# Keeping a comparison's row of numbers in a PSUM bank: a graph network's first edge loop on one Trainium2 core

## The chip, the cores and the metric

The kernel runs on one core of a Trainium2 chip. The metric is the device time of one execution in microseconds. Engines are named as in the profile: PE is TensorE's matmul, PEld its weight load, DVE is VectorE, ACT is ScalarE, POOL is GpSimd, SP is SyncE; a q behind a name is the engine's sequencer.

## The reference

A graph has 12500 nodes with 128 features and 212500 directed edges `src -> dst`, sorted by `dst`; each edge has 128 attributes and one of 8 types. Two layers follow one another, each with a residual and a layer norm over the features:

```python
# layer 0: a relational layer
x_transformed = jnp.einsum('ni,rio->rno', x, weight)        # 8 products per node
messages = x_transformed[edge_type, dst]
out = jax.ops.segment_sum(messages, src, num_segments=N) + bias
x = layernorm(x + out)
# layer 1: an edge network and a node network
h = relu(group_norm(concat([x[src], edge_attr]) @ W1a + b1a))
h = relu(group_norm(h @ W1b + b1b))
agg = segment_mean(h, dst)
g = relu(group_norm(concat([x, agg]) @ W2a + b2a))
x = layernorm(x + g @ W2b + b2b)
```

All numbers are float32.

## The kernel before

There are four stages, each a block of its own that ends before the next begins. `phase_tables` sorts the edges by source and writes the table of the 8 products of each node to HBM (`y_table`). `phase_edges0` is the first loop over the edges, `phase_edges1` the second, `phase_nodes2` the node network.

Both loops go in groups of `QT` = 4 tiles of 128 edges, 416 groups in all, 1664 tiles. Each engine has its own program. Within a group, work is handed on by semaphores, and each engine's instructions run in the order written. `spans(eng, lag)` gives each engine steps over the groups in which a later piece of work runs some groups behind (`lag`), with rings of `DEEP` = 4 or `RING` = 2 buffers. The second loop is not touched by the change.

In the first loop (`windowed` is true for this graph), a group `q` goes so:

- ACT copies the 4 columns of row numbers of the group to `y_idx` (line 869). It waits until the gathers of group q - 4, which used the same buffer, have landed.
- POOL issues 4 indirect DMAs (line 738). Each gathers 128 rows of 512 bytes of `y_table` to `vals`, by the numbers in `y_idx`. It waits for `y_idx` and until PE is through with group q - 4.
- DVE makes the selection matrices `picks` (line 770): in one instruction, 4 tiles x 256 columns, it compares the row `k.iota` (0 to 255, the same for every tile and every partition) with the edge's source number `k.src_rel`, spread over the 256 columns. The result is 1 where they are equal and else 0. It makes `hot` in the same way for the second loop: line 774 compares the first 64 numbers of the row with `k.rel` (4 tiles x 64), line 776 compares a row `k.apart` with `k.step` (64). All inputs lie in SBUF.
- PE multiplies `vals` with `picks` (line 830), which adds each edge's message up in one of 256 columns, in PSUM (`ps_span`), two spans of 256 for each group. Ahead of this in each step it multiplies the edge attributes with a half of `W1a` (line 609); ACT copies the product out of PSUM (line 616), and SP stores it for the second loop.
- DVE adds both spans of group q - 2 to the sums `k.acc` in SBUF at a column read from a register (line 785). One input lies in PSUM, one in SBUF.
- SP loads attributes (line 598) and stores the products (602) and `hot` (700).
- Every fourth step, one tile of nodes whose sums are complete is normalised and multiplied (lines 621 to 689: PE, ACT, DVE and SP in turn).

DVE's order in a step is 770, 774, 776, 785 twice, then the node lines 639, 649 and 654. The second loop has indirect DMAs too (line 1027), and DVE instructions with two inputs in SBUF (lines 1171, 1190) and with one in PSUM and one in SBUF (line 1184).

PSUM has 8 banks of 512 float32 a partition. The first loop uses 7: `ps_span` 2, `ps_a` 2, `ps_node` 2, `ps_xa` 1.

Of the kernel before, what the change touches and what calls it, by code (L numbers as in the profile page):

```python
# [32 lines left out]
FP32, BF16, I32 = mybir.dt.float32, mybir.dt.bfloat16, mybir.dt.int32  # L33
ALU, ACT, AX = mybir.AluOpType, mybir.ActivationFunctionType, mybir.AxisListType

P = 128
# [10 lines left out]
QT = 4  # L47
# [7 lines left out]
WIDTH = 64  # L55
HOT = (QT + 1) * WIDTH
# [5 lines left out]
BANK = 512  # L62
# [4 lines left out]
SPAN = 256  # L67
# [26 lines left out]
def quads(eng, lag):  # L94

    for step, at in pipeline(eng, Q, lag, TURN):
        yield step % RING, at


def had(q, n):  # L100

    return q - n >= 0 if isinstance(q, int) else True


def uses(q, slot, each, ring=RING):

    return (q - slot) * (each // ring) + each
# [9 lines left out]
def spread(per_group, parts, k):  # L117

    return per_group.unsqueeze(2).broadcast_to((parts, per_group.shape[1], k))
# [389 lines left out]
def compare_keys(nc, keys_row, key_f, q, eq, s):  # L509

    for j in range(QT):
        last = nc.vector.tensor_scalar(eq[:, j, :], keys_row[:, j * P:(j + 1) * P], key_f[:, bass.ds(q * QT + j, 1)],
                                       None, ALU.is_equal)
    last.then_inc(s, 1)


def first_of_key(nc, dve, q, lower, eq, before, key_f, key_trash, dup, mixed, idx, found):

    nc.vector.tensor_tensor(before, eq, lower.unsqueeze(1).broadcast_to((P, QT, P)), ALU.mult).then_inc(found, 1)
    dve.wait_ge(found, q * 4 + 1)  # L520
    nc.vector.tensor_reduce(dup, before, AX.X, ALU.max).then_inc(found, 1)
    dve.wait_ge(found, q * 4 + 2)
    nc.vector.tensor_tensor(mixed, dup, key_trash[:, bass.ds(q * QT, QT)], ALU.mult).then_inc(found, 1)
    dve.wait_ge(found, q * 4 + 3)
    nc.vector.tensor_tensor(idx, mixed, key_f[:, bass.ds(q * QT, QT)], ALU.add).then_inc(found, 1)
# [11 lines left out]
def phase_edges0(nc, k):  # L537
# [5 lines left out]
    with ExitStack() as ctx:  # L543
        sb = lambda n, s, d: ctx.enter_context(nc.sbuf_tensor(n, s, d))
        sem = lambda n: ctx.enter_context(nc.semaphore(n))
        y_idx = sb("e0_y_idx", [P, DEEP, QT], I32)
        vals = sb("e0_vals", [P, DEEP, QT, C], FP32)
        picks = sb("e0_picks", [P, DEEP, QT, SPAN], FP32)
        hot = sb("e0_hot", [P, DEEP, HOT], FP32)
# [14 lines left out]
        ps_a = ctx.enter_context(nc.psum_tensor("e0_ps_a", [P, QT * H], FP32))  # L564
        ps_node = ctx.enter_context(nc.psum_tensor("e0_ps_node", [P, RING, BANK], FP32))
        ps_xa = ctx.enter_context(nc.psum_tensor("e0_ps_xa", [P, 2, H], FP32))
        ps = ps_span[:].rearrange("p r (j c) -> p r j c", c=C)
        ps_s, ps_t, ps_rows = ps_node[:, 0, 0:P], ps_node[:, 1, 0:P], ps_span[:, :, 0:P]
        y_ready, picks_ready, spans_ready, added_up = sem("e0_y_idx_ready"), sem("e0_picks"), sem("e0_spans"), sem("e0_added_up")
# [9 lines left out]
        a_ready, a_kept = sem("e0_a_ready"), sem("e0_a_kept")  # L579
        a_stored = [sem(f"e0_a_stored{i}") for i in range(DEEP)]  # L580
        hot_ready, hot_stored = sem("e0_hot_ready"), [sem(f"e0_hot_stored{i}") for i in range(DEEP)]
        node_ready, centred, squared, var_ready, sd_ready, reciprocal = (
            sem(f"e0_{n}") for n in ("node", "centred", "squared", "var", "sd", "reciprocal"))
        x1_ready, turned, xT_ready, xa_ready, xa_kept, x1_out, xa_out = (
# [5 lines left out]
        def tile_at(slot, at, lag):  # L590

            i = at(lag, DEEP) if slot == lag % DEEP else None
            return None if isinstance(i, int) and i >= Y_TILES else i
# [41 lines left out]
        def sum_squares(dve, i):  # L635
            dve.wait_ge(squared, i + 1)
            if had(i, 1):
                dve.wait_ge(sd_ready, i)
            nc.vector.tensor_reduce(ss[:], square[:], AX.X, ALU.add).then_inc(var_ready, 1)
# [7 lines left out]
        def scale_node(dve, i):  # L647
            dve.wait_ge(sd_ready, i + 1)
            nc.vector.reciprocal(rs[:], sd[:]).then_inc(reciprocal, 1)
            dve.wait_ge(reciprocal, i + 1)  # L650
            if had(i, 1):
                dve.wait_ge(turned, i)
                dve.wait_ge(x1_out, i * 16)
            nc.vector.tensor_scalar(x1[:], ps_s, rs[:, 0:1], None, ALU.mult).then_inc(x1_ready, 1)
# [108 lines left out]

        def vector_steps(dve, windowed):
            if windowed:
                for slot, at in spans(dve, SCALE):
                    if (q := at(0)) is not None:
                        if had(q, DEEP):
                            dve.wait_ge(spans_ready, q - (DEEP - 1))
                        nc.vector.tensor_tensor(picks[:, slot], k.iota[:].unsqueeze(1).broadcast_to((P, QT, SPAN)),  # L770
                                                spread(k.src_rel[:, bass.ds(q * QT, QT)], P, SPAN), ALU.is_equal).then_inc(picks_ready, 1)
                        if had(q, DEEP):
                            dve.wait_ge(hot_stored[slot], uses(q - DEEP, slot, 16, DEEP))
                        nc.vector.tensor_tensor(hot[:, slot, 0:QT * WIDTH].rearrange("p (j n) -> p j n", j=QT), k.iota[:, 0:WIDTH].unsqueeze(1).broadcast_to((P, QT, WIDTH)),
                                                spread(k.rel[:, bass.ds(q * QT, QT)], P, WIDTH), ALU.is_equal).then_inc(hot_ready, 1)
                        nc.vector.tensor_tensor(hot[:, slot, QT * WIDTH:HOT].unsqueeze(1), k.apart[:].unsqueeze(1), spread(k.step[:, bass.ds(q, 1)], P, WIDTH),
                                                ALU.is_equal).then_inc(hot_ready, 1)
                    if (q := at(SUM)) is not None:
                        firsts = [dve.value_load(k.src_first[0:1, bass.ds(q * PAIRS + j, 1)], min_val=0, max_val=NODES) for j in range(PAIRS)]
                        dve.wait_ge(spans_ready, q + 1)  # L780
                        for j in range(PAIRS):
                            if had(q, 1) or j > 0:
                                dve.wait_ge(added_up, q * PAIRS + j)
                            span = k.acc[:, bass.ds(firsts[j], SPAN)]
                            nc.vector.tensor_tensor(span, ps_span[:, at_slot(slot, SUM), j * SPAN:(j + 1) * SPAN], span, ALU.add).then_inc(added_up, 1)  # L785
                    if (i := tile_at(slot, at, VAR)) is not None:
                        sum_squares(dve, i)
                    if (i := tile_at(slot, at, SCALE)) is not None:
                        scale_node(dve, i)
                return  # L790
            for slot, at in quads(dve, KEYS):
                if (q := at(GATHER)) is not None:
                    s = at_slot(slot, GATHER)
                    if had(q, RING):
                        dve.wait_ge(gathered[s], uses(q - RING, s, 16 * QT))

                    nc.vector.scalar_tensor_tensor(out=y_idx[:, s, :], in0=k.dst_f[:, bass.ds(q * QT, QT)], scalar=float(R),
                                                   in1=k.type_i[:, bass.ds(q * QT, QT)], op0=ALU.mult, op1=ALU.add).then_inc(y_ready, 1)
                if (q := at(KEYS)) is not None:
                    s = at_slot(slot, KEYS)  # L800
                    dve.wait_ge(keys_in[s], uses(q, s, 16))
                    if had(q, RING):
                        dve.wait_ge(sum_ready, q - 1)
                    compare_keys(nc, keys[:, s, :], k.src_f, q, eq[:, s], eq_ready)
                    dve.wait_ge(eq_ready, q + 1)
                    if had(q, RING):
                        dve.wait_ge(added, (q - 1) * (16 * QT))
                    first_of_key(nc, dve, q, k.lower[:], eq[:, s], before[:], k.src_f, k.src_trash, dup[:], mixed[:],
                                 idx[:, s, :], found)
            for slot, at in pipeline(dve, Y_TILES, 0):  # L810
                t = at(0)
                dve.wait_ge(rows_turned, t + 1)
                nodes = k.acc[:, bass.ds(t * P, P)]
                nc.vector.tensor_tensor(nodes, ps_rows[:, slot, :], nodes, ALU.add).then_inc(rows_kept, 1)
            for slot, at in pipeline(dve, Y_TILES, 0):
                sum_squares(dve, at(0))
                scale_node(dve, at(0))
# [102 lines left out]
        @block.vector  # L920
        def _(dve):
            either(k, dve, vector_steps)
# [584 lines left out]
```

## Time and profile before

| | us |
|---|---|
| median of 3 runs | 5186.16 (5183.62 to 5208.49) |
| the profiled execution | 5186.69 |
| its span, first to last instruction | 5184.9 |

| engine | busy us | share of the span | instructions |
|---|---|---|---|
| PE | 4463.2 | 86% | 26637 |
| PEld | 3620.0 | 70% | 26637 |
| DVE | 3737.2 | 72% | 5575 |
| ACT | 2766.9 | 53% | 5406 |
| POOL | 3700.8 | 71% | 3523 |

The span is cut into 40 equal slices of 130 us below; each digit is a busy share in tenths. The tables stage fills the first two or three, the first loop the next 17, the second loop the 18 after those, the node stage the last one or two.

```profile
PE   6767777778877777877759999999999999999987
DVE  8854444444444444444539999999999999999969
ACT  3322222222222222222228888888888888888855
POOL 4637777777777777777757777777777777777710
PEclk8889999999999999999979999999999999999999
DMA  5466777767777777777757777777777777777744
```

The share of an engine is an average over stages with different limits. The mean granted clock of TensorE is 0.955.

### The profile page before, as it was taken

How to read it: one execution, taken by the hardware profiler on the slowest of the kernel's cores; microseconds unless marked ns; L12 is line 12 of the kernel's file. 1: busy time of each engine (PE TensorE's matmuls, PEld its weight loads, DVE VectorE, ACT ScalarE, POOL GpSimd, SP SyncE). 2: the span in 40 equal slices, each digit the busy share in tenths (PEclk: the TensorE clock that was granted, in tenths of full speed). 3: DMA queues.
4: the chain of work that ended last, by engine and by line, in shares of the span. 5: the costliest groups of instructions: out<-in, count | busy, mean ns of one | idle time of the engine just before them, and what ended most of it. 6: DMA issues, size and time to landing. Idle time of an engine off the chain costs nothing. (4 is left out here: it accounts for less than half of the span.)

```text
span 5184.9 us, 106510 instructions
## 1 busy us (share of the span) xinstructions
PE 4463.2 (86%) x26637; PEld 3620.0 (70%) x26637; DVE 3737.2 (72%) x5575; ACT 2766.9 (53%) x5406; POOL 3700.8 (71%) x3523
## 2 busy tenths in 40 slices
PE   6767777778877777877759999999999999999987
PEld 3345656556655566656638888888888888888866
DVE  8854444444444444444539999999999999999969
ACT  3322222222222222222228888888888888888855
POOL 4637777777777777777757777777777777777710
PEclk8889999999999999999979999999999999999999
DMA  5466777767777777777757777777777777777744
GB/s 215 163 224 221 222 230 232 237 222 239 239 230 231 238 229 243 235 232 231 244 180 218 230 231 230 228 227 230 230 230 228 228 230 230 230 229 227 230 149 157
DMA packets 597886, 1157.35 MB, mean 223 GB/s; under 512 B 162417, under 2 KB 335218, under 8 KB 597042
## 3 DMA queue, kind: packets, MB, share of 16 engines
q1 hardware_dynamic: 462114, 821.76, 48.0%
q0 software_dynamic: 134688, 328.18, 22.0%
q10 hardware_dynamic: 1008, 6.54, 0.3%
q8 instruction: 32, 0.52, 0.0%
q14 instruction: 44, 0.36, 0.0%
HBM read 759.57 MB, written 396.45 MB: 223 GB/s over the span
## 5 line engine op out<-in xcount | busy, mean ns | idle before, releaser
L738 POOL DMA_INDIRECT e_vals<-y_table,e_y_idx x1664 | 1789.9, 1076 | 521.4 <-issue 482.8
L1027 POOL DMA_INDIRECT e_xa<-xa_table,e_xa_idx x1664 | 1760.7, 1058 | 552.2 <-issue 494.4
L616 ACT COPY e_edge_a<-e_ps_a 128x1024 f32<-128x1024 f32 x416 | 421.0, 1012 | 1730.4 <-PE e_ps_a L609 1730.4
L830 PE MATMUL e_ps_span<-e_picks,e_vals 128*128 128x256 f32 x3328 | 899.1, 418 | 509.6 <-DMA e_vals<-y_table,e_y_idx 486.0
L830 PEld LDWEIGHTS e_ps_span<-e_picks,e_vals 128*128 128x128 f32 x3328 | 654.0, 204 | 718.1 <-issue 497.7
L785 DVE TENSOR_TENSOR acc<-e_ps_span,acc 128x256 f32 x832 | 353.6, 425 | 1070.1 <-PE e_ps_span L830 942.6
L609 PE MATMUL e_ps_a<-w1a_e,e_ea 128*128 128x256 f32 x3328 | 817.2, 390 | 15.5 <-DMA e_ea<-in_ea_T 15.5
L609 PEld LDWEIGHTS e_ps_a<-w1a_e,e_ea 128*128 128x128 f32 x3328 | 646.2, 199 | 147.8 <-issue 45.4
L1067 PE MATMUL e_psB<-w1b_c,e_hT 128*128 128x128 f32 x3328 | 688.1, 289 | 0.0
L1068 PE MATMUL e_psB<-w1b_c,e_hT 128*128 128x128 f32 x3328 | 645.4, 276 | 0.0
L1111 ACT ACTIVATE e_hT<-e_psT,gn1a 128x512 f32<-128x512 f32 x832 | 635.1, 763 | 3.6 <-PE e_psT L1042 3.3
L1067 PEld LDWEIGHTS e_psB<-w1b_c,e_hT 128*128 128x128 f32 x3328 | 504.7, 192 | 94.6 <-issue 94.6
L770 DVE TENSOR_TENSOR e_picks<-iota,src_rel 128x1024 f32<-128x1024 f32 x416 | 507.5, 1220 | 24.5 <-issue 24.4
L1171 DVE TENSOR_TENSOR e_a<-e_edge_a,e_xa 128x1024 f32<-128x1024 f32 x416 | 505.0, 1214 | 25.7 <-DMA e_xa<-xa_table,e_xa_idx 20.8
L1190 DVE TENSOR_TENSOR e_norm_a<-e_a,e_rs 128x1024 f32<-128x1024 f32 x416 | 518.1, 1245 | 0.1
L1068 PEld LDWEIGHTS e_psB<-w1b_c,e_hT 128*128 128x128 f32 x3328 | 507.1, 193 | 0.0
L1164 DVE TENSOR_REDUCE e_ss_a<-e_sq_a 128x32 f32<-128x1024 f32 x416 | 502.2, 1207 | 0.0
L1042 PE MATMUL e_psT<-eye,e_norm_a 128*128 128x128 f32 x3328 | 456.8, 281 | 42.8 <-DVE e_norm_a L1190 42.8
L1100 ACT ACTIVATE e_sq_a<-e_a 128x1024 f32<-128x1024 f32 x416 | 440.4, 1059 | 51.0 <-DVE e_a L1171 25.6
L1082 PE MATMUL e_psM<-e_h,e_hot 128*64 128x129 f32 x3328 | 457.9, 279 | 0.4 <-issue 0.4
L1042 PEld LDWEIGHTS e_psT<-eye,e_norm_a 128*128 128x128 f32 x3328 | 358.9, 141 | 116.7 <-issue 73.8
L1082 PEld LDWEIGHTS e_psM<-e_h,e_hot 128*64 128x64 f32 x3328 | 356.5, 136 | 50.5 <-issue 1.1
(208 smaller groups left out, 5787.6 us busy)
## 6 DMA issues: line engine op xcount, KB each, us to landing
edge_a<-e_edge_a SPq DMA_DIRECT2D x416, 512.0 KB
e_edge_a<-edge_a SPq DMA_DIRECT2D x416, 512.0 KB
e_ea<-in_ea_T SPq DMA_DIRECT2D x416, 256.0 KB, 3.0
hot<-e_hot SPq DMA_DIRECT2D x416, 160.0 KB
e_hot<-hot SPq DMA_DIRECT2D x416, 160.0 KB
y_table<-t_y SPq DMA_DIRECT2D x98, 512.0 KB, 2.8
e_vals<-y_table,e_y_idx POOLq DMA_INDIRECT x1664
e_xa<-xa_table,e_xa_idx POOLq DMA_INDIRECT x1664
```

The source lines that it names most:

```text
L609: last = nc.tensor.matmul(ps_a[:, j * H:(j + 1) * H], ea[:, slot, j * P:(j + 1) * P], k.w1a_e[:], start=True, stop=True)
L738: nc.gpsimd.indirect_dma_start(vals[:, slot, j, :], None, k.y.rearrange("n (r c) -> (n r) c", r=R), bass.IndirectOffsetOnAxis(ap=y_idx[:, ...
L770: nc.vector.tensor_tensor(picks[:, slot], k.iota[:].unsqueeze(1).broadcast_to((P, QT, SPAN)), spread(k.src_rel[:, bass.ds(q * QT, QT)], P, ...
L830: last = nc.tensor.matmul(ps_span[:, slot % RING, half * SPAN:(half + 1) * SPAN], vals[:, slot, j, :], picks[:, slot, j, :], start=j % PAI ...
L1027: nc.gpsimd.indirect_dma_start(xa[:, s, j, :], None, k.xa, bass.IndirectOffsetOnAxis(ap=xa_idx[:, s, j:j + 1], axis=0)).then_inc(gathered[ ...
L1042: last = nc.tensor.transpose(psT[:, half, j, :], norm_a[:, s, j * H + half * P:j * H + (half + 1) * P], k.eye[:])
L1067: nc.tensor.matmul(psB[:, s, j, :], hT[:, s, 0, j, :], k.w1b_c[:, 0, :], start=False, stop=False)
L1068: last = nc.tensor.matmul(psB[:, s, j, :], hT[:, s, 1, j, :], k.w1b_c[:, 1, :], start=False, stop=j == QT - 1)
L1082: last = nc.tensor.matmul(psM[0:WIDTH, 0:SW], hot[:, of, j * WIDTH:(j + 1) * WIDTH], h[:, s, j, :], start=j == 0, stop=j == QT - 1 and not ...
L1111: nc.scalar.activation(flat(hT[:, s, half]), flat(psT[:, half]), ACT.Relu, bias=k.gn1a[:, 1, half:half + 1], scale=k.gn1a[:, 0, half:half ...
L1171: nc.vector.tensor_tensor(a[:, s, :], edge_a[:, s, :], xa[:, s].rearrange("p j h -> p (j h)"), ALU.add).then_inc(S["a"], 1)
L1190: nc.vector.tensor_tensor(groups(norm_a[:, s, :], QT * G), groups(a[:, at_slot(slot, GN_A, DEEP), :], QT * G), spread(rs[:, slot % RING, 0 ...
```

## The change

A fifth PSUM tensor, `e0_ps_iota`, takes the eighth PSUM bank of the first loop. Ahead of the loop DVE copies the row `k.iota` (256 numbers) and the row `k.apart` (64) into it and waits for both copies. In the loop, the three comparisons read their first input from this bank in place of SBUF; the second input stays in SBUF. Their number, shapes, outputs, order and waits are as before.

```diff
         ps_xa = ctx.enter_context(nc.psum_tensor("e0_ps_xa", [P, 2, H], FP32))
+        ps_iota = ctx.enter_context(nc.psum_tensor("e0_ps_iota", [P, BANK], FP32))
...
+        iota_ready = sem("e0_iota")
...
         def vector_steps(dve, windowed):
             if windowed:
+                nc.vector.tensor_copy(ps_iota[:, 0:SPAN], k.iota[:]).then_inc(iota_ready, 1)
+                nc.vector.tensor_copy(ps_iota[:, SPAN:SPAN + WIDTH], k.apart[:]).then_inc(iota_ready, 1)
+                dve.wait_ge(iota_ready, 2)
                 for slot, at in spans(dve, SCALE):
...
-                        nc.vector.tensor_tensor(picks[:, slot], k.iota[:].unsqueeze(1).broadcast_to((P, QT, SPAN)),
+                        nc.vector.tensor_tensor(picks[:, slot], ps_iota[:, 0:SPAN].unsqueeze(1).broadcast_to((P, QT, SPAN)),
                                                 spread(k.src_rel[:, bass.ds(q * QT, QT)], P, SPAN), ALU.is_equal).then_inc(picks_ready, 1)
...
-                        nc.vector.tensor_tensor(hot[:, slot, 0:QT * WIDTH].rearrange("p (j n) -> p j n", j=QT), k.iota[:, 0:WIDTH].unsqueeze(1).broadcast_to((P, QT, WIDTH)),
+                        nc.vector.tensor_tensor(hot[:, slot, 0:QT * WIDTH].rearrange("p (j n) -> p j n", j=QT), ps_iota[:, 0:WIDTH].unsqueeze(1).broadcast_to((P, QT, WIDTH)),
...
-                        nc.vector.tensor_tensor(hot[:, slot, QT * WIDTH:HOT].unsqueeze(1), k.apart[:].unsqueeze(1), spread(k.step[:, bass.ds(q, 1)], P, WIDTH),
+                        nc.vector.tensor_tensor(hot[:, slot, QT * WIDTH:HOT].unsqueeze(1), ps_iota[:, SPAN:SPAN + WIDTH].unsqueeze(1), spread(k.step[:, bass.ds(q, 1)], P, WIDTH),
```

## Rows read from the trace of the kernel before

**Rows 1.** Windows: stretch, length, busy us per engine, PEclk, DMA share, GB/s

```profile
340.70:2637.50 2296.80, 1788.83 (x7186) 1382.86 (x7184) 1094.92 (x2343) 570.18 (x1289) 1789.87 (x1664) 0.94 0.72 233
...
2700.00:5050.00 2350.00, 2310.35 (x18100) 2016.43 (x18101) 2232.27 (x2577) 1982.87 (x3785) 1747.21 (x1652) 0.99 0.74 224
```

**Rows 2.** Groups by line: out<-in, shapes, count | busy us, mean ns | idle before, releasers

```profile
L738 POOL DMA_INDIRECT e_vals<-y_table,e_y_idx x1664 | 1789.9, 1076 | 521.4 <-issue 482.8
...
L830 PE MATMUL e_ps_span<-e_picks,e_vals 128*128 128x256 f32 x3328 | 899.1, 418 | 509.6 <-DMA e_vals<-y_table,e_y_idx 486.0
...
L785 DVE TENSOR_TENSOR acc<-e_ps_span,acc 128x256 f32 x832 | 353.6, 425 | 1070.1 <-PE e_ps_span L830 942.6
...
L770 DVE TENSOR_TENSOR e_picks<-iota,src_rel 128x1024 f32<-128x1024 f32 x416 | 507.5, 1220 | 24.5 <-issue 24.4
...
L774 DVE TENSOR_TENSOR e_hot<-iota,rel 128x256 f32<-128x256 f32 x416 | 175.9, 423 | 112.8 <-DMA hot<-e_hot 111.7
...
L776 DVE TENSOR_TENSOR e_hot<-apart,step 128x64 f32<-128x64 f32 x416 | 90.9, 219 | 0.0
```

**Rows 3.** One tile's instructions: ns min/median/max, first and last start in us

```profile
L830 PE MATMUL e_ps_span<-e_picks,e_vals x3328: 378/380/796, 351.5 to 2644.1; 128*128 128x256 f32 x196
L738 POOL DMA_INDIRECT e_vals<-y_table,e_y_idx x1664: 947/952/2002, 340.7 to 2636.6; - x185
...
L770 DVE TENSOR_TENSOR e_picks<-iota,src_rel x416: 1211/1216/1296, 331.4 to 2628.0; 128x1024 f32<-128x1024 f32 x139
```

**Rows 4.** Timeline, first loop: start us, us, engine, line, what [idle before, releaser]

```profile
1603.28 0.95 POOL L738 DMA_INDIRECT e_vals<-y_table,e_y_idx  x1 [0.30 <-issue]
1603.30 0.99 DVE L785 TENSOR_TENSOR acc<-e_ps_span,acc 128x256 f32 x2 [2.66 <-PE e_ps_span L830]
...
1604.40 1.22 DVE L770 TENSOR_TENSOR e_picks<-iota,src_rel 128x1024 f32<-128x1024 f32 x1
1604.54 1.91 POOL L738 DMA_INDIRECT e_vals<-y_table,e_y_idx  x1 [0.30 <-issue]
...
1605.87 0.22 DVE L776 TENSOR_TENSOR e_hot<-apart,step 128x64 f32<-128x64 f32 x1
...
1607.40 0.18 ACT L869 COPY e_y_idx<-y_rows 128x4 int32 x1
...
1609.61 1.22 DVE L770 TENSOR_TENSOR e_picks<-iota,src_rel 128x1024 f32<-128x1024 f32 x1
...
1610.52 1.14 POOL L738 DMA_INDIRECT e_vals<-y_table,e_y_idx  x1 [0.30 <-issue]
...
1615.71 0.95 POOL L738 DMA_INDIRECT e_vals<-y_table,e_y_idx  x1 [0.30 <-issue]
```

**Rows 5.** Timeline of POOL, first loop's start and end

```profile
355.95 0.95 POOL L738 DMA_INDIRECT e_vals<-y_table,e_y_idx  x1 [0.30 <-issue]
357.20 1.18 POOL L738 DMA_INDIRECT e_vals<-y_table,e_y_idx  x1 [0.30 <-issue]
...
2627.02 0.95 POOL L738 DMA_INDIRECT e_vals<-y_table,e_y_idx  x1 [0.30 <-issue]
2628.28 1.72 POOL L738 DMA_INDIRECT e_vals<-y_table,e_y_idx  x1 [0.30 <-issue]
```

**Rows 6.** Timeline of DVE and of POOL in the second loop

```profile
3501.25 1.21 DVE L1171 TENSOR_TENSOR e_a<-e_edge_a,e_xa 128x1024 f32<-128x1024 f32 x1
...
3502.07 1.21 POOL L1027 DMA_INDIRECT e_xa<-xa_table,e_xa_idx  x1 [0.30 <-issue]
...
3503.11 0.69 DVE L1184 TENSOR_TENSOR e_norm_b<-e_psB,e_rs 128x512 f32<-128x512 f32 x1
...
3503.59 0.95 POOL L1027 DMA_INDIRECT e_xa<-xa_table,e_xa_idx  x1 [0.30 <-issue]
```

**Rows 7.** The page's slices: GB/s moved in each fortieth of the span

```profile
GB/s 215 163 224 221 222 230 232 237 222 239 239 230 231 238 229 243 235 232 231 244 180 218 230 231 230 228 227 230 230 230 228 228 230 230 230 229 227 230 149 157
```

## The prediction

> **What bounds the kernel now.** I read the windows view first. The first loop over the edges runs from 340.7 to 2637.5 us, 2296.8 us of the 5184.9 us span. In it PE works 1788.8 us, DVE 1094.9, ACT 570.2 and POOL 1789.9 [rows 1]. No engine is full by this count, and the first and fourth differ by 1 us, so the busy times alone do not name the limit. The groups by line do. POOL has only one kind of work here, the 1664 gathers of line 738: busy 1789.9 us at a mean of 1076 ns, idle before them 521.4 us, of which 482.8 us is "issue", that is, waiting for nothing that the profile shows [rows 2]. 1789.9 + 521.4 = 2311.3 us is the whole loop and 14.5 us ahead of its first gather. In the timeline the idle time is the same 0.30 us ahead of each gather [rows 4, 5]. So POOL issues gathers back to back: (521.4 - 14.5) / 1663 = 305 ns between two, a pitch of 1076 + 305 = 1381 ns, and 1664 of these are 2298 us: the loop runs at POOL's pace. What the others do idles: DVE stands idle for 1070.1 us ahead of line 785, 942.6 of them for PE, and PE waits 486.0 us at line 830 for gathers to land [rows 2].
>
> The chain that ended last is of little use here, since it follows the end of the node stage only; each loop has to be read in its own window.
>
> Then the question is why a gather takes 1076 ns. Its shortest is 947 and its median 952 ns, its longest 2002 [rows 3]: more than half of them take one fixed time, and the mean comes from a tail. The timeline shows where the tail lies. The gather at 1603.28 starts together with the two additions of line 785 and takes 0.95. The gather at 1604.54 starts while the comparison of line 770 (from 1604.40) runs; lines 774 and 776 follow it without a gap until 1606.09, and the gather takes 1.91, ending 0.36 after them. The gather at 1610.52 starts inside the comparison that runs from 1609.61 to 1610.83 and takes 1.14 [rows 4]. Over the whole loop, 280 gathers have an addition of line 785 running 50 ns after their start, from the one at 355.95 to the one at 2627.02, and none takes over 1.0 us. 508 have one of the comparisons 770, 774, 776 running at that point, from 357.20 to 2628.28, and 384 of these take over 1.0 us [rows 5].
>
> What tells these two kinds of DVE work apart? Not the operation: all four lines are tensor_tensor. Lines 770, 774 and 776 read both inputs in SBUF (the row of numbers and the indices); line 785 reads one in PSUM and one in SBUF [rows 2]. That PSUM input is the first operand and the SBUF input the second, just what the change gives to the comparisons. The second loop has the same pair. The gather at 3502.07 starts inside line 1171, which reads e_edge_a and e_xa, both in SBUF, and takes 1.21. The gather at 3503.59 starts inside line 1184, whose inputs are e_psB in PSUM and e_rs in SBUF, and takes 0.95 [rows 6]. So a gather that begins while DVE reads two SBUF inputs is held until DVE is through, and one beside a PSUM and an SBUF input is not.
>
> The Trainium skill, page "SBUF — State Buffer", section "Who interferes with whom", says that a DVE instruction with two SBUF inputs takes the read interface that it shares with GpSimd and contends with a GpSimd instruction that reads SBUF, while one with at most one SBUF input stays off it. The same section speaks against this change too: it infers that generating DMA descriptors needs the write interface, so that a tensor_tensor does not hold up a POOL-issued DMA at all. By the one reading the change frees the gathers, by the other the time stays 5186.7 us. The rows disagree with the second: 1.91 and 1.14 us against 0.95 beside line 785 [rows 4].
>
> **The change part by part.** *The comparisons' first input moves to PSUM.* It takes the tail off the gathers: 1664 x 0.952 = 1584.1 us in place of 1789.9 [rows 2, 3], which is 205.8 us less. All of it is on the path, because POOL never rests for more than its 0.3 us except at the start. No other DVE work of the loop has two SBUF inputs: lines 639, 649 and 654 are a reduction, a reciprocal and a scaling with one tensor input each.
>
> *The comparisons' own length.* The trace before has no comparison with a PSUM input and none that reads one PSUM row again and again. The nearest rows are line 774 (256 elements, both SBUF, 423 ns) and line 785 (256 elements, PSUM and SBUF, 425 ns) [rows 2]. The lower bound is 0: I see no reason for a gain, since the length goes by elements. For the upper I allow twice the present 1220 + 423 + 219 = 1862 ns in a group of four tiles. I take 0, as the two rows are the same shape. Either end costs nothing in time: DVE works 1094.9 / 416 = 2.63 us a group, and the new pitch of a group is (1584.1 + 521.4 - 14.5) / 416 = 5.03 us, which leaves 2.4 us.
>
> *Two copies and a wait ahead of the loop.* 256 and 64 elements; by lines 774 and 776 at most 423 + 219 = 642 ns, once. Behind the wait on DVE stand the first comparison (331.4) and all after it; PE takes the first comparison's result at 351.5 and POOL's first gather waits for ACT, at 340.7 [rows 3]. The cover is 15 us; without it the cost would be 0.7 us. So 0.
>
> *What becomes late next.* With POOL at 5.03 us a group, PE's 1788.8 / 416 = 4.30 us make it 86% busy, still below. The ring of four buffers lets POOL run ahead: the indices for the group whose first gather starts at 1615.71 were written at 1607.58, 8.1 us before [rows 4]. This wait goes round once in four groups, so a pitch shorter by 0.5 us takes 2 us of those 8. Transfers carry 233 GB/s at a DMA share of 0.72 [rows 1]; at the new pitch that would be 233 x 2296.8 / 2091 = 256 GB/s at a share of 0.79. The highest slice of the whole run stands at 244 GB/s [rows 7], so this is the one place where the new pace is outside what the trace shows. I take 0 for it and keep the bound for the range.
>
> *The rest.* The first loop's tail, the second loop and the node stage run the same instructions. The second loop's comparisons are precomputed; its own instructions with two SBUF inputs stay. There PE works 2310.4 of 2350 us [rows 1], so the gathers held there set nothing.
>
> **The sum.** 5186.7 us (the profiled execution; its span is 5184.9) - 205.8 + 0 + 0 = 4980.9 us. That execution lies 0.5 us over the median of 5186.2, so I take 4981.
>
> **The rivals.**
> *A. Full release, as summed:* 4981 us. The few waits of POOL for ACT and PE may grow by some us, and the exact length of a free gather is uncertain by 1 or 2 ns (3 us in all), so 4970 to 4998.
> *B. Partial release: the transfers cannot follow.* If the loop's bytes, 233 GB/s x 2296.8 us = 535 MB, can go no faster than the 244 GB/s of the best slice [rows 7], the loop takes 2193 us, 103.5 less than now: 5083 us. For it: the gathers are small packets, and PE already waits for them 486.0 us. Against: the share is only 0.72, and that wait is there because the gathers are issued late.
> *C. Nothing moves:* 5187 us. Either the hold comes from the second operand's place in the instruction or from DVE's activity as such. Against: line 785 has its second operand in SBUF as well and holds nothing, 280 times. This is also where the skill's inference on the write interface leads.
> *D. Slower: comparisons from PSUM become the bound.* If reading one PSUM row four times over while PE writes other banks went at a third of the speed, the three comparisons would take 5.6 us a group and DVE 2.63 + 3.7 = 6.35; 416 x 6.35 = 2642 us, 345 more than now: 5532 us. It decides from the point where DVE's 2.63 us pass 5.52, the present pitch, so at 1.86 + 2.89 = 4.75 us of comparisons, 2.55 times their length. Against it is line 785, which reads PSUM beside the same PE writes at 425 ns.
>
> **How the numbers follow.** A 0.84, B 0.09, C 0.05, D 0.02. The predicted time is A's, 4981. A alone holds 84%, so the range needs little of the others, but the open cost of the transfers belongs in it in part: 4965 to 5040. A measurement of this kernel can tell about 0.5% (26 us) from no change. Faster by more: A and B, 0.93. Same: C, 0.05. Slower: D, 0.02.
>
> **What would show it.** In the changed kernel line 738 must have a mean near 952 ns, with its longest close to its median; the gathers of line 1027, which nothing touches, keep their mean near 1058. The window of the first loop must be near 2091 us, and the second's length unchanged. Lines 770, 774 and 776 must stay at 1220, 423 and 219 ns within a few per cent. PE's wait at line 830 for landing gathers should fall from 486.0 to about 280 us. If the mean at line 738 falls but POOL's idle time rises with ACT or PE as its releaser, B is right; if the mean stays at 1076 ns, C; if the comparisons grow past 4.75 us a group, D. Wrong would also be a second loop that runs otherwise: its length depends on nothing that I changed in the sum.

## The result, and the profile after

The changed kernel takes 4979.97 us (median of 4 runs, 4975.99 to 4981.64) against 5186.93 us before (4 runs): a ratio of 0.9591, 95% interval 0.9565 to 0.9618, 207 us less. The forecast was 4981.

The windows view of the changed kernel shows where it came from. The first row is the whole first loop, the second a stretch of the second loop as long as that of [rows 1]. Columns are stretch, length, busy us of PE, PEld, DVE, ACT and POOL, granted clock, DMA share and GB/s.

```profile
338.30:2428.40 2090.10, 1723.55 (x7179) 1333.82 (x7178) 1092.69 (x2343) 568.98 (x1287) 1583.20 (x1664) 0.97 0.79 256
2490.00:4840.00 2350.00, 2309.51 (x18088) 2014.80 (x18089) 2229.60 (x2570) 1980.73 (x3782) 1751.28 (x1651) 0.99 0.74 224
```

The first loop takes 2090.1 us where it took 2296.8 [rows 1], 206.7 us less. POOL's busy time fell from 1789.9 to 1583.2 us, 206.7 us less as well. DVE worked 1092.7 us where it had worked 1094.9. The second loop shows the same busy shares as before.

The groups by line of the changed kernel (lines have moved by two to five: 738 is now 740, 770, 774 and 776 are 775, 779 and 781, 785 is 790, 830 is 835, 1027 is 1032):

```profile
L1032 POOL DMA_INDIRECT e_xa<-xa_table,e_xa_idx x1664 | 1764.7, 1061 | 551.4 <-issue 491.7
L740 POOL DMA_INDIRECT e_vals<-y_table,e_y_idx x1664 | 1583.2, 951 | 521.4 <-issue 457.7
...
L835 PE MATMUL e_ps_span<-e_picks,e_vals 128*128 128x256 f32 x3328 | 858.0, 403 | 366.6 <-DMA e_vals<-y_table,e_y_idx 332.9
...
L611 PE MATMUL e_ps_a<-w1a_e,e_ea 128*128 128x256 f32 x3328 | 800.4, 384 | 15.5 <-DMA e_ea<-in_ea_T 15.5
...
L775 DVE TENSOR_TENSOR e_picks<-e_ps_iota,src_rel 128x1024 f32<-128x1024 f32 x416 | 506.4, 1217 | 16.9 <-issue 16.9
...
L779 DVE TENSOR_TENSOR e_hot<-e_ps_iota,rel 128x256 f32<-128x256 f32 x416 | 174.6, 420 | 116.8 <-DMA hot<-e_hot 115.1
L781 DVE TENSOR_TENSOR e_hot<-e_ps_iota,step 128x64 f32<-128x64 f32 x416 | 89.5, 215 | 0.0
```

A gather takes 951 ns where it took 1076 [rows 2], and POOL's idle time is 521.4 us in both. The comparisons are as long as before, within 4 ns. The gathers of the second loop take 1061 ns on average, against 1058 before.

One line's instructions, shortest, median and longest in ns, changed kernel; then the timeline of POOL and of DVE:

```profile
L740 POOL DMA_INDIRECT e_vals<-y_table,e_y_idx x1664: 947/952/1100, 338.3 to 2427.4; - x185
```

```profile
1618.46 0.95 POOL L740 DMA_INDIRECT e_vals<-y_table,e_y_idx  x1 [0.30 <-issue]
...
1622.23 0.95 POOL L740 DMA_INDIRECT e_vals<-y_table,e_y_idx  x1 [0.30 <-issue]
...
1617.38 1.21 DVE L775 TENSOR_TENSOR e_picks<-e_ps_iota,src_rel 128x1024 f32<-128x1024 f32 x1
...
1621.98 1.23 DVE L775 TENSOR_TENSOR e_picks<-e_ps_iota,src_rel 128x1024 f32<-128x1024 f32 x1 [0.19 <-issue]
```

The tail is gone: the longest gather is 1100 ns, the very first, and not 2002 [rows 3]. The gather at 1622.23 starts 0.25 us into a comparison of 1.23 us and takes 0.95. The one at 1604.54 in [rows 4] started 0.14 us into the same comparison and took 1.91.

The slices of the page, GB/s:

```profile
GB/s 209 171 224 241 245 253 259 258 258 258 257 257 258 255 256 259 261 259 259 200 217 222 224 230 230 229 230 228 230 227 230 230 230 230 228 229 227 230 147 151
```

The slices of the first loop hold 241 to 261 GB/s once it is under way; the highest of before was 244 [rows 7].

### The profile page after: what moved, and what is told of

Same layout as the page of the kernel before. It is cut to its first block and busy times, and to the rows that moved or that the text cites. A ratio compares the mean times of both kernels' runs of the same rounds, so it can differ in the third digit from the quotient of the medians.

```text
span 4979.4 us, 106512 instructions
## 1 busy us (share of the span) xinstructions
PE 4403.7 (88%) x26637; PEld 3572.6 (72%) x26637; DVE 3735.7 (75%) x5577; ACT 2767.1 (56%) x5406; POOL 3498.5 (70%) x3523
## 5 line engine op out<-in xcount | busy, mean ns | idle before, releaser
L1032 POOL DMA_INDIRECT e_xa<-xa_table,e_xa_idx x1664 | 1764.7, 1061 | 551.4 <-issue 491.7
L740 POOL DMA_INDIRECT e_vals<-y_table,e_y_idx x1664 | 1583.2, 951 | 521.4 <-issue 457.7
L835 PE MATMUL e_ps_span<-e_picks,e_vals 128*128 128x256 f32 x3328 | 858.0, 403 | 366.6 <-DMA e_vals<-y_table,e_y_idx 332.9
L835 PEld LDWEIGHTS e_ps_span<-e_picks,e_vals 128*128 128x128 f32 x3328 | 627.8, 197 | 572.1 <-issue 316.6
L611 PE MATMUL e_ps_a<-w1a_e,e_ea 128*128 128x256 f32 x3328 | 800.4, 384 | 15.5 <-DMA e_ea<-in_ea_T 15.5
L611 PEld LDWEIGHTS e_ps_a<-w1a_e,e_ea 128*128 128x128 f32 x3328 | 631.6, 194 | 141.4 <-issue 44.6
L775 DVE TENSOR_TENSOR e_picks<-e_ps_iota,src_rel 128x1024 f32<-128x1024 f32 x416 | 506.4, 1217 | 16.9 <-issue 16.9
L1195 DVE TENSOR_TENSOR e_norm_a<-e_a,e_rs 128x1024 f32<-128x1024 f32 x416 | 518.6, 1247 | 0.1
L1105 ACT ACTIVATE e_sq_a<-e_a 128x1024 f32<-128x1024 f32 x416 | 440.3, 1058 | 50.0 <-issue 25.4
```

The source lines that it names most:

```text
L611: last = nc.tensor.matmul(ps_a[:, j * H:(j + 1) * H], ea[:, slot, j * P:(j + 1) * P], k.w1a_e[:], start=True, stop=True)
L740: nc.gpsimd.indirect_dma_start(vals[:, slot, j, :], None, k.y.rearrange("n (r c) -> (n r) c", r=R), bass.IndirectOffsetOnAxis(ap=y_idx[:, ...
L775: nc.vector.tensor_tensor(picks[:, slot], ps_iota[:, 0:SPAN].unsqueeze(1).broadcast_to((P, QT, SPAN)), spread(k.src_rel[:, bass.ds(q * QT, ...
L835: last = nc.tensor.matmul(ps_span[:, slot % RING, half * SPAN:(half + 1) * SPAN], vals[:, slot, j, :], picks[:, slot, j, :], start=j % PAI ...
L1032: nc.gpsimd.indirect_dma_start(xa[:, s, j, :], None, k.xa, bass.IndirectOffsetOnAxis(ap=xa_idx[:, s, j:j + 1], axis=0)).then_inc(gathered[ ...
L1195: nc.vector.tensor_tensor(groups(norm_a[:, s, :], QT * G), groups(a[:, at_slot(slot, GN_A, DEEP), :], QT * G), spread(rs[:, slot % RING, 0 ...
```

## The experiments

Theory 1: POOL's pace sets the first loop, and a gather that starts while DVE runs an instruction with two inputs in SBUF is held until that instruction ends. Its rivals: another property of the comparisons holds the gathers (the first input's place, their number, a row shared with other work), DVE's load as such, or a limit right behind POOL that the change happens not to touch. All edits are to the changed kernel. The ratios are to the kernel before, timed again beside each group of runs: 5190.79 us for the first four runs, 5192.57 for the next four, 5189.15 for the last four.

**The inputs in the other order.**

```diff
-nc.vector.tensor_tensor(picks[:, slot], ps_iota..., spread(k.src_rel...), ALU.is_equal)
+nc.vector.tensor_tensor(picks[:, slot], spread(k.src_rel...), ps_iota..., ALU.is_equal)
```

(and so for the other two)

> The changed kernel with the two inputs of the three comparisons in the other order: the indices in SBUF first, the row in PSUM second. Theory 1 (a gather is held by a DVE instruction that has two SBUF inputs, whatever their order): no comparison holds a gather, the gathers keep a mean of 951 ns, time 4980 us. Rival (what holds a gather is an SBUF operand in the first place, which line 785 and the changed comparisons don't have): all gathers held as before, mean near 1076 ns, 5187 us. Rival (the second place in SBUF): it says the same as theory 1 here, but it falls already with the changed kernel, whose second inputs are in SBUF.

Measured: 4980.25 us, ratio 0.9595 (0.9575 to 0.9615). A gather takes 952 ns. The order of the inputs doesn't matter, so an SBUF operand in the first place is not what holds a gather.

**Only the large comparison in PSUM.**

```diff
-...ps_iota[:, 0:WIDTH]...   (256 elements)
+...k.iota[:, 0:WIDTH]...
-ps_iota[:, SPAN:SPAN + WIDTH]...   (64 elements)
+k.apart[:]...
```

> The changed kernel, but only the comparison of 1024 elements (line 770 of the kernel before) reads its row from PSUM; those of 256 and 64 elements read both inputs in SBUF. Before, 329 gathers that started in the large comparison were over 1.0 us and carried 196 us over 952 ns, 55 that started in the one of 256 elements 9.8 us, none in the one of 64. Theory 1: 196 of the 206 us come back, 4981 + 11 = 4992 us, mean of a gather 958 ns. Rival (each of the three holds alike, by number and not by length): two of three stay, 5118 us.

Measured: 4986.17 us, ratio 0.9605 (0.9584 to 0.9625); a gather takes 958 ns, POOL's busy time is 11 us over the changed kernel's. The rival by number said 5118 us and is out by 130 us.

**Only the two small ones in PSUM.**

```diff
-...ps_iota[:, 0:SPAN]...   (1024 elements)
+...k.iota[:]...
```

> The mirror of the last: only the comparisons of 256 and 64 elements read their row from PSUM, the one of 1024 reads both inputs in SBUF. Theory 1: 10 us of the 206 come back, 5177 us, mean of a gather 1070 ns. Rival (by number): two of three come back, 5050 us.

Measured: 5171.32 us, ratio 0.997 (0.9956 to 0.9984); a gather takes 1065 ns. POOL's busy time is 17.9 us less than before, where 10 us had been expected; the rival said 137 us. So nearly all of the gain sits in the one instruction of 1.22 us. The rows of the last two runs:

```profile
L740 POOL DMA_INDIRECT e_vals<-y_table,e_y_idx x1664 | 1594.3, 958 | 521.4 <-issue 457.6
```

```profile
L740 POOL DMA_INDIRECT e_vals<-y_table,e_y_idx x1664 | 1772.0, 1065 | 521.3 <-issue 482.4
```

**A copy of the row, but in SBUF.**

```diff
-ps_iota = ctx.enter_context(nc.psum_tensor("e0_ps_iota", [P, BANK], FP32))
+ps_iota = ctx.enter_context(nc.sbuf_tensor("e0_ps_iota", [P, BANK], FP32))
```

> The changed kernel, but the copy of the row lies in another SBUF buffer and not in PSUM; the same instructions otherwise. Theory 1: nothing is gained, 5187 us, mean of a gather 1076 ns. Rival (the gain comes from the row having a buffer of its own, away from what others use, or from the wait ahead of the loop): 4980 us.

Measured: 5183.23 us, ratio 0.9984 (0.9971 to 0.9998); a gather takes 1069 ns:

```profile
L740 POOL DMA_INDIRECT e_vals<-y_table,e_y_idx x1664 | 1778.4, 1069 | 521.3 <-issue 481.2
```

It has every instruction of the changed kernel and at most some 8 us of its 207. POOL's busy time is 11.5 us less than before. What counts is the memory that the row lies in.

**One more comparison of 1024 elements a group, with its row in PSUM or in SBUF.**

```diff
+nc.vector.tensor_tensor(spare[:], ps_iota[:, 0:SPAN]..., spread(k.src_rel...), ALU.is_equal)   # or k.iota[:]
```

> The changed kernel with one more comparison of 1024 elements a group on DVE, behind the other three; it writes a buffer that nobody reads, and its row comes from PSUM. DVE's work goes from 2.63 to 3.85 us of a 5.02 us group. Theory 1: no gather is held, DVE stays below POOL, 4980 us. Rival (DVE's load as such, or its late additions, would set the loop): over 5050 us.

> The same as the last, but the added comparison reads its row in SBUF. DVE's work is the same to the nanosecond. Theory 1: gathers that start in the added comparison are held until 825 ns after its end, as before by the large one, which cost 196 us: 5175 us. Rival: as the run with the row in PSUM, whatever that shows.

Measured: 4983.68 us (ratio 0.9601, 0.9566 to 0.9637) with the row in PSUM, 5144.24 us (0.9908, 0.9873 to 0.9944) with the row in SBUF. The added instruction is line 786 in both. The row in PSUM first, then the row in SBUF:

```profile
L741 POOL DMA_INDIRECT e_vals<-y_table,e_y_idx x1664 | 1582.7, 951 | 521.4 <-issue 454.2 <-ACT e_y_idx L879 46.0 <-PE e_ps_span L840 21.3
...
L786 DVE TENSOR_TENSOR e_spare<-e_ps_iota,src_rel 128x1024 f32<-128x1024 f32 x416 | 504.5, 1213 | 0.0
```

```profile
L786 DVE TENSOR_TENSOR e_spare<-iota,src_rel 128x1024 f32<-128x1024 f32 x416 | 506.0, 1216 | 0.0
...
L741 POOL DMA_INDIRECT e_vals<-y_table,e_y_idx x1664 | 1750.1, 1052 | 521.4 <-issue 471.0 <-ACT e_y_idx L879 36.8 <-PE e_ps_span L840 13.7
```

The two kernels' added work differs by 1.5 us in all and their median time by 160.6 us. In the two profiled executions the time differs by 171.6 us (5154.75 and 4983.18) and POOL's busy time by 1750.1 - 1582.7 = 167.4 us. This is the hold alone, with nothing else changed. The size was off by 31 us (5175 expected). The added instruction holds fewer gathers than line 770 did, and for less time: 309 gathers of this trace run beside it and take over 1.0 us, 166.6 us over 952 ns in all, where the expectation counted 329 and 196 us at line 770. The timeline of the kernel with the row in SBUF shows the hold being made:

```profile
1501.64 1.22 DVE L786 TENSOR_TENSOR e_spare<-iota,src_rel 128x1024 f32<-128x1024 f32 x1
1502.51 1.17 POOL L741 DMA_INDIRECT e_vals<-y_table,e_y_idx  x1 [0.30 <-issue]
...
1506.34 1.22 DVE L786 TENSOR_TENSOR e_spare<-iota,src_rel 128x1024 f32<-128x1024 f32 x1
1506.49 1.89 POOL L741 DMA_INDIRECT e_vals<-y_table,e_y_idx  x1 [0.30 <-issue]
```

Line 786 ends at 1502.86 and at 1507.56, the gathers at 1503.68 and 1508.38: both 0.82 us after it.

**The comparison as four tensor_scalar instructions, with the row in SBUF or in PSUM.**

```diff
-nc.vector.tensor_tensor(picks[:, slot], ps_iota..., spread(k.src_rel...), ALU.is_equal)
+for j in range(QT):
+    last = nc.vector.tensor_scalar(picks[:, slot, j, :], k.iota[:], k.src_rel[:, bass.ds(q * QT + j, 1)], None, ALU.is_equal)   # or ps_iota[:, 0:SPAN]
```

> The changed kernel, but the comparison of 4 x 256 elements is made by four tensor_scalar instructions of 256, which read the row in SBUF and the edge's number as a scalar pointer: one tensor input, in SBUF. Theory 1 in its narrow form (only a second tensor input takes what the gather needs): no hold, gathers at 951 ns, 4980 us. Rival: a copy-like instruction with all its operands in SBUF runs at twice the rate (about 0.25 us each in place of 0.42, by the row of 256 elements), uses both ports, and holds gathers too; being short, each holds little: (0.13 us squared / 2) / 1.3 us x 4 x 416, some 10 to 30 us, 4990 to 5010 us. The Trainium skill, SBUF - State Buffer, Who interferes with whom, says of such two-port instructions that they and GpSimd block each other fully.

> The same four tensor_scalar instructions with the row in PSUM. Both readings: one element a cycle, about 0.42 us each, no hold, 4980 us. It is the control for the run with the row in SBUF.

Measured: 4990.14 us (ratio 0.9616, 0.9581 to 0.9652) with the row in SBUF, 4980.44 us (0.9591, 0.9556 to 0.9627) in PSUM. The instructions' lengths, row in SBUF, then row in PSUM:

```profile
L776 DVE TENSOR_SCALAR e_picks<-iota,src_rel x1664: 332/345/585, 333.6 to 2434.5; 128x256 f32<-128x256 f32 x185
```

```profile
L776 DVE TENSOR_SCALAR e_picks<-e_ps_iota,src_rel x1664: 471/475/485, 331.8 to 2425.1; 128x256 f32<-128x256 f32 x185
```

POOL's gathers, in the same order:

```profile
L740 POOL DMA_INDIRECT e_vals<-y_table,e_y_idx x1664 | 1589.6, 955 | 521.5 <-issue 460.3
```

```profile
L740 POOL DMA_INDIRECT e_vals<-y_table,e_y_idx x1664 | 1583.2, 951 | 521.3 <-issue 460.8
```

With the row in SBUF the instruction is shorter, a median of 345 against 475 ns (about 250 and 420 were expected), but its longest is 585 where the one in PSUM never passes 485. Some gathers are held too: 62 take over 1.0 us where the control has one, and POOL's busy time is 6.4 us more than in the control. The gather at 390.43 us starts 0.15 us into such an instruction and ends 0.82 us after it. So an instruction with a single tensor input in SBUF can hold a gather, here one that runs at the higher rate, and DVE's own instruction then varies. The narrow form of theory 1 is out; the rival's lower bound, 4990, is what came. The edge's number, which the instruction reads as a scalar, lies in SBUF in both runs; whether it takes part in the hold was not tried apart. The Trainium skill, page "SBUF — State Buffer", section "Who interferes with whom", counts tensor_scalar among the instructions that can run in a two-port mode, and says that whichever of DVE and GpSimd takes the shared pair first blocks the other for a whole instruction. It lets DVE instructions with at most one SBUF input go free only outside that mode, a condition that the prediction left out. The trace agrees as far as it goes: 345 against 475 ns for the rate, 955 against 951 ns on POOL's side, and 585 ns at most on DVE's.

**DVE loaded to its limit: two and three more comparisons with rows in PSUM.**

```diff
+# twice, or three times; each waits for the one before, which writes the same buffer
+nc.vector.tensor_tensor(spare[:], ps_iota[:, 0:SPAN]..., spread(k.src_rel...), ALU.is_equal)
```

> The changed kernel with two more comparisons of 1024 elements a group on DVE, rows in PSUM, results read by nobody. It tries rival D's point of decision: DVE's work is 2.63 + 2 x 1.22 = 5.07 us a group, just over POOL's 5.02, without any hold. Theory (DVE sets the loop once its work passes the pace, and its waits come on top, since it can't fill them): 5000 us at least, by 0.3 us of waits a group 5125 us. Rival (DVE far from any limit, or the waits hide): 4980 us.

> Three more such comparisons: DVE's work is 6.29 us a group, past the kernel before's pace of 5.52. Theory: the loop goes by DVE, 416 x (6.29 - 5.02) = 528 us longer than the changed kernel, 5508 us, and more by what DVE waits; no gather is held.

Measured: 5335.3 us (ratio 1.0286, 1.0266 to 1.0306) and 5822.52 us (1.1222, 1.1195 to 1.1249). POOL's gathers, two more, then three more:

```profile
L741 POOL DMA_INDIRECT e_vals<-y_table,e_y_idx x1664: 946/952/1101, 340.2 to 2777.8; - x185
```

```profile
L741 POOL DMA_INDIRECT e_vals<-y_table,e_y_idx x1664: 946/952/1101, 340.5 to 3262.4; - x185
```

A stretch of each first loop, two more, then three more:

```profile
400.00:2600.00 2200.00, 1637.86 (x6486) 1291.86 (x6484) 1851.90 (x2870) 515.59 (x1166) 1423.50 (x1497) 0.92 0.68 219
```

```profile
400.00:3000.00 2600.00, 1785.62 (x6371) 1357.31 (x6371) 2274.31 (x3192) 506.41 (x1149) 1396.23 (x1469) 0.84 0.57 182
```

No gather is held, but the pitch of a group is (2777.8 - 340.2) / 1663 x 4 = 5.86 us and 7.03 us. DVE is busy for 1851.90 of 2200 us and 2274.31 of 2600, that is 4.93 and 6.15 us of each group. (The 5.07 and 6.29 of the expectations add whole lengths; in the trace, instructions that follow one another at once overlap a little.) So DVE sets the loop while it still stands idle for 0.9 us of each group. The waits fit a circle between two engines: DVE adds spans only when PE has them, and PE waits for the node tile that DVE scales in the same order of work (stretch 400 to 2600 us, two more; us in total, times, longest):

```profile
PE e_ps_node L630 <- DVE e_x L657: 350.3, 84, 4.9
DVE acc L799 <- issue: 245.4, 356, 1.8
PE e_ps_span L844 <- DVE acc L799: 209.9, 107, 2.7
```

Both sizes were missed, 5000 to 5125 us expected against 5335, and 5508 against 5823. The granted clock is 0.92 and 0.84 in these stretches where it is 0.97 in the changed kernel, so PE's own work is longer as well; its share in the miss was not tried apart.

**A quarter of the gathers taken off POOL, in the second loop and in the first.**

```diff
-for j in range(QT):
+for j in range(QT - 1):
     nc.gpsimd.indirect_dma_start(...)
+sp.dma_start(xa[:, s, QT - 1, :], k.xa[0:P, :]).then_inc(edge_a_in[s], 16)   # first loop: vals, k.y, ea_in
```

> The changed kernel, but in the second loop the fourth tile of each group takes the first 128 rows of the table by a plain transfer on SP's queue in place of its own rows by POOL, so a quarter of the gathers is left out and the bytes stay. It tries what the prediction said of the second loop, that the gathers held there set nothing. POOL waits there for nothing but its 0.3 us either, and its pace falls from 5.46 to some 4.1 us a group. Theory (PE sets the second loop): 4980 us. Rival (POOL's pace sets it and PE only fills it): the loop shortens to PE's own 5.37 us a group, 37 us less: 4943 us.

> The same in the first loop: the fourth tile of each group takes the table's first 128 rows by a plain transfer on SP's queue, a quarter of the gathers is left out, the bytes stay. It asks what bounds the first loop once POOL is out of the way (3.77 us a group). Theory (PE is next, 4.2 us of work a group and some waits): near 4.5 us a group, 4980 - 416 x 0.52 = 4764 us. Rival (the transfers are at their limit at the 260 GB/s that the changed kernel moves, rival B of the prediction one step on): nothing gained, over 4950 us.

Both kernels leave out the rows that a quarter of the gathers would bring, so they measure room and compute something else.

Measured, second loop: 4970.54 us, ratio 0.9581 (0.9564 to 0.9599). That is 9.4 us under the changed kernel, but the two ratios' intervals overlap. POOL now waits in the second loop for the indices of a buffer that is not yet free:

```profile
POOL e_xa L1033 <- DMA e_xa_idx<-in_src_quads: 643.6, 304, 44.6
```

So it is well ahead. The second loop, from its first addition (line 1176 of the changed kernel) to its last product (line 1087), takes 2288.8 us here and 2295.5 to 2304.8 us in the 13 other traces, before and changed among them: it is 7 to 16 us shorter, where the rival expected 37. PE sets all but that.

Measured, first loop: 4593.41 us, ratio 0.8853 (0.8836 to 0.887), 387 us under the changed kernel. The gathers, and the window from 500 to 2000 us:

```profile
L744 POOL DMA_INDIRECT e_vals<-y_table,e_y_idx x1248: 946/952/1101, 340.3 to 2046.8; - x179
```

```profile
500.00:2000.00 1500.00, 1431.68 (x6330) 1153.33 (x6329) 952.94 (x2080) 517.12 (x1170) 1035.17 (x1089) 1.00 0.94 312
```

PE is busy for 1431.7 of 1500 us, the granted clock is 1.00 (2.4 GHz), and the transfers carry 312 GB/s. The gain is well over the 216 us expected (4764 us): a group takes (2046.8 - 340.3) / 1247 x 3 = 4.11 us and not 4.5, as PE hardly waits and, at the higher clock, works 3.92 us of it where 4.2 had been put. Neither PE (1723.55 of 2090.10 us) nor the transfers (256 GB/s) were at their limits in the changed kernel; POOL alone was. Of the kernels that fetch every row, none is faster than the changed one beyond the noise.

## Why the prediction was right, and where it was not

*POOL's pace bounds the first loop.* Shown three ways: the loop's length and POOL's busy time fell by the same 206.7 us; a hold put back by one more comparison brought back 160 us with DVE's load unchanged; and a quarter of the gathers taken off brought 387 us more.

*A gather's tail is a hold by DVE's two inputs in SBUF.* Shown, by the pair with the added comparison and by the copy of the row in SBUF. Rival C, by which a tensor_tensor holds up no gather, is out with them: 1069 ns with the row in SBUF, 951 in PSUM. *Which part of a gather needs what DVE holds* is not shown. That POOL reads the row numbers in SBUF at a gather's start would fit; it was not tried.

*Until when a hold lasts* was read wrongly. The prediction took the gather at 1604.54 to be held until lines 774 and 776 were through as well, "ending 0.36 after them". The hold ends with the one instruction that runs when the gather starts. Line 770 ended at 1605.62 and the gather at 1606.45, 0.83 after it; for the gather at 1610.52 it is again 0.83 [rows 4], for the one at 3502.07 in the second loop 0.82 [rows 6], and in the run with the row in SBUF 0.82 twice. The 0.36 was line 774's and 776's length taken from 0.83. It didn't touch the sum, which was made from the median. It does explain why the comparison of 1.22 us had 196 of the 206 us.

*Which gathers are held* can be told more sharply than "a gather that begins while DVE reads two SBUF inputs". In the trace of the kernel before, a gather that starts in the first 0.03 us of line 770 is free, and the 340 that start between 0.05 us after its start and 0.13 us before its end all end 0.82 to 0.84 us after it. Later starts lose nothing, since 0.13 + 0.82 is the free length.

*The sum.* 205.8 us of gathers against 206.7 measured; 1584.1 us against 1583.2. The comparisons' cost of 0 held (1217, 420 and 215 ns). So did the one for the two copies, as far as one trace each can tell: the first gather starts at 338.3, where it started at 340.7 before.

*Rival B* was given a ceiling of 244 GB/s from the best slice of the kernel before. That row was no ceiling: it was what POOL let through. The changed kernel moves 256 GB/s at the share of 0.79 that the prediction worked out, and the kernel with fewer gathers 312.

*Rival D's point of decision* was wrong. It was put where DVE's work fills the old pitch of 5.52 us, comparisons at 2.55 times their length. The two loaded runs give a pitch some 0.9 us over DVE's busy time. A straight line through both passes 5.52 at about 4.6 us of busy time, which leaves 4.6 - 0.77 = 3.8 us for comparisons of 1.86: about twice their length (an estimate from two runs). Busy time alone is not an engine's limit where it waits in turn for another.

*PE's wait for landing gathers* should have fallen to about 280 us; it fell to 332.9. The term left out is PE's own work. Line 830 fell by 41 us (899.1 [rows 2] to 858.0), line 609 by 17, from this row of the kernel before to the 800.4 of line 611:

```profile
L609 PE MATMUL e_ps_a<-w1a_e,e_ea 128*128 128x256 f32 x3328 | 817.2, 390 | 15.5 <-DMA e_ea<-in_ea_T 15.5
```

That goes with the granted clock up from 0.94 [rows 1] to 0.97 in the loop, and what PE doesn't work it waits.

*"The gathers held there set nothing"*, of the second loop, is right but for the 7 to 16 us by which the run with fewer gathers shortened that loop.

## What to carry to other kernels

Where POOL issues indirect DMAs back to back, look at the spread of one DMA's length and not at its mean: a shortest and a median that agree, with a longest of twice that, say that something holds it, and the timeline tells which instruction runs at its start. A constant operand is a cheap thing to move: in PSUM it cost a bank that was free and nothing in DVE's time. The gain is to be had only where POOL's pace sets the loop; in the second loop of this kernel a quarter of the gathers less brought 7 to 16 us, so the same holds set next to nothing there.

## What the runs showed of the hardware

An indirect DMA of 128 rows on POOL took 0.95 us and another 0.30 us until the next, whatever its row's size (512 bytes in the first loop, 1024 in the second). If it started at least 0.05 us into a DVE tensor_tensor with two SBUF inputs and more than 0.13 us before its end, it ended 0.82 to 0.84 us after that instruction. A comparison by tensor_scalar with all in SBUF took a median of 345 ns for 256 elements and 475 ns with the row in PSUM, while tensor_tensor took a mean of 423 ns with both inputs in SBUF and 420 with one in PSUM.
